# Mixing query-key with the Gram blocks in 32x32 tiles over all 16 sub-arrays

### What is the reference?

```python
h = tok(x) ++ txt                       # patches @ W (768 -> 256), then text: [8, 192, 256]
n = layernorm(h)
q, k, v = (sigmoid(4 * (batchnorm(n @ W.T) * g + b - 1)) for W, g, b in (q, k, v))
qk = heads(q * k) * 16 ** -0.5          # per head [n, 16]
vv = einsum("bhnd,bhne->bhde", v, v)    # Gram block of each batch and head, 16 x 16
att = einsum("bhnd,bhde->bhne", qk, vv) # the mixing
h = h + att @ Wp.T + bp
n = layernorm(h)
h = h + (layernorm(gelu(n @ ternary(W_fc).T)) * ln_w + ln_b) @ ternary(W_proj).T
```

### Which lines change?

Each chunk of 128 features is four blocks of 32 features, two heads each, so only the four 32x32 blocks on the diagonal of a Gram matrix hold something. The mixing now takes these blocks alone. For turn r = 0 to 3 (the batch's number modulo 4), block i of the features goes to the output block (i + r) modulo 4, so that the 16 products of four batches lie on 16 different sub-arrays. The result of a turn therefore comes out with its feature blocks rotated. The projection weights are loaded in four copies, one rotated for each turn, and the tokens are renumbered so that a turn's tokens (one image tile and two text tiles, 384 columns) stand together. A bank holds 384 columns of one chunk and turn; there are eight evictions of 384 columns where there were six of 512. The mixing of a chunk is issued as a whole, and no projection stands between. The splitting of the projection weights covers 2048 columns, in two steps on VectorE, and its place in the queues of ScalarE and VectorE is another. VectorE multiplies query and key of the second image chunk, which GpSimd did before. The load of the projection weights waits for the image embedding, since it lands in other memory, and the text is loaded to strided tiles. The feed-forward part goes through the tiles in the new order.

```diff
-            def mix(c, group):
-
-                what = ("mix", c, group)
-                bank = claim(what)
+            def mix(c):
+
+                banks = [claim(("mix", c, turn)) for turn in range(TURNS)]
                 qk = act_qkv[:, qkv_index(Q, c), :]
...
-                for i, b in enumerate(batches):
-                    last = pe.matmul(bank[:, width * i:width * (i + 1)], gram[:, c, b, :],
-                                     qk[:, first + width * i:first + width * (i + 1)], start=True, stop=True)
-                last.then_inc(bank_full[BANK[what]], 1)
+                def blocks(group, width, first, batch):
+                    for turn in range(TURNS):
+                        for i in range(TURNS):
+                            rows = slice(BLOCK * i, BLOCK * (i + 1))
+                            j = (i + turn) % TURNS
+                            last[turn] = pe.matmul(
+                                banks[turn][BLOCK * j:BLOCK * (j + 1), P * group + first:P * group + first + width],
+                                gram[rows, c, batch + turn, BLOCK * i:BLOCK * (i + 1)],
+                                qk[rows, GROUP * group + P * turn + first:GROUP * group + P * turn + first + width],
+                                start=True, stop=True)
+
+                last = {}
+                pe.wait_ge(gram_ready, 2 * c + 1)
+                pe.wait_ge(qk_text_ready, 2 * c + 1)
+                blocks(1, TEXT_TOKENS, 0, 0)
+                pe.wait_ge(gram_ready, 2 * c + 2)
+                pe.wait_ge(qk_text_ready, 2 * c + 2)
+                blocks(2, TEXT_TOKENS, 0, TURNS)
+                pe.wait_ge(qk_image_ready[c], 1)
+                for half in range(2):
+                    blocks(0, IMAGE_TOKENS, IMAGE_TOKENS * half, TURNS * half)
+                for turn in range(TURNS):
+                    last[turn].then_inc(bank_full[BANK[("mix", c, turn)]], 1)
...
-            for group in (first, second):
-                for c in range(DIM_CHUNKS):
-                    mix(c, group)
-            mix(0, image)
-            proj_group(0)
-            mix(1, image)
-            proj_group(1)
-            proj_group(2, (0,))
+            for c in range(DIM_CHUNKS):
+                mix(c)
+            pe.wait_ge(w_proj_lo_ready, 2)
+            for pair in range(5):
+                proj(pair)
             x2T_group(0)
-            proj_group(2, (1,))
+            proj(5)
...
+            def w_proj_low(turns):
+                dve.wait_ge(w_proj_hi_ready, 1)
+                dve.tensor_tensor(w_proj_lo[:, turns, :, :], w_proj[:, turns, :, :],
+                                  w_proj_hi[:, turns, :, :].bitcast(fp32), ALU.subtract).then_inc(w_proj_lo_ready, 1)
+
             qkv_statistics(Q, 1, first)
+            w_proj_low(slice(0, 2))
             qkv_statistics(Q, 1, second)
+            query_key(0, first)
+            query_key(0, second)
             qkv_statistics(Q, 1, image)
             qkv_affine(Q, 1)
-            query_key(0, first)
             qkv_affine_end(Q, 1)
-            query_key(0, second)
             gram_scaled(0, 0)
             gram_scaled(0, 1)
             query_key(1, first)
             gram_scaled(1, 0)
+            gram_scaled(1, 1)
             query_key(1, second)
-            gram_scaled(1, 1)
-            att_lo(0, 0, first)
+            query_key(1, image)
+            for c, turn in MIX_ORDER[:3]:
+                att_lo(c, turn)
+            w_proj_low(slice(2, 4))
+            for c, turn in MIX_ORDER[3:]:
+                att_lo(c, turn)
             ternary_down(1)
...
-            residual(0)
+            for pair in range(2):
+                residual(pair)
             second_norm(0)
```

More of the change, by code:

```diff
@@ L34 @@
 GROUPS = TILES // GROUP_TILES
+TURNS = 4
+BLOCK = P // TURNS
 DIM_CHUNKS = DIM // P
@@ L99, in bank_uses, with proj @@
             use(("gram", c, half), ((1, 5), (2, 3))[c][half])
[L101 to L109, removed]
+    for c in range(DIM_CHUNKS):
+        for turn in range(TURNS):
+            use(("mix", c, turn), ((1, 4, 5, 2), (0, 6, 7, 3))[c][turn])
+    def proj(pair, bank):
+        use(("proj", 2 * pair), bank)
@@ L110, in x2T, with up, gT @@
+    def x2T(s, banks):
         for k, bank in enumerate(banks):
[L111 to L116, removed]
+            use(("x2T", k, s), bank)
+    def up(s, i):
+        use(("up", GROUP_TILES * s + i), 2 * (i % 2))
+    def gT(s, i, bank=4):
         for c in (2 * i, 2 * i + 1):
-            use(("gT", c, group), bank + c % 2)
-    use(("mix", 0, image), 2)
-    proj(first, 0, 1)
@@ L122, in bank_uses @@
[L122 to L132, removed]
-    use(("rows",), 5)
[L134 to L138, removed]
+            use(("gT", c, s), bank + c % 2)
+    for pair, bank in enumerate((1, 0, 4, 6, 5)):
+        proj(pair, bank)
+    x2T(0, (2, 3))
+    proj(5, 7)
+    use(("ffn_rows",), 4)
@@ L139, in bank_uses @@
+    up(0, 0)
+    use(("rows",), 5)
+    up(0, 1)
+    x2T(1, (6, 7))
+    up(0, 2)
+    up(0, 3)
+    up(1, 0)
     for i in range(GROUP_TILES):
-        gT(first, i, (4, 6, 6, 4)[i])
+        gT(0, i, (4, 6, 6, 4)[i])
         if i + 1 < GROUP_TILES:
-            up(second, i + 1)
+            up(1, i + 1)
         if i == 1:
-            x2T(image, (4, 5))
-    up(image, 0)
+            x2T(2, (4, 5))
+    up(2, 0)
     for i in range(GROUP_TILES):
-        gT(second, i)
+        gT(1, i)
         if i + 1 < GROUP_TILES:
-            up(image, i + 1)
-        use(("down", GROUP_TILES * first + i), 6 + i % 2)
@@ L152, in bank_uses @@
-    gT(image, 0)
+            up(2, i + 1)
+        use(("down", i), 6 + i % 2)
+    gT(2, 0)
     for i in range(GROUP_TILES):
         if i + 1 < GROUP_TILES:
-            gT(image, i + 1, (0, 4, 0)[i])
-        use(("down", GROUP_TILES * second + i), (6, 7, 2, 3)[i])
+            gT(2, i + 1, (0, 4, 0)[i])
+        use(("down", GROUP_TILES + i), (6, 7, 2, 3)[i])
     for i in range(GROUP_TILES):
-        use(("down", GROUP_TILES * image + i), (6, 7, 4, 5)[i])
+        use(("down", 2 * GROUP_TILES + i), (6, 7, 4, 5)[i])
@@ L205, in block @@
         gram, _, after = place("gram", [P, DIM_CHUNKS, BATCHES, P], fp32, after)
[L206 to L207 removed]
+        w_qkv, at_w_qkv, after = place("w_qkv", [P, DIM_CHUNKS, 3 * DIM], fp32, after)
+        assert after <= at_g + 2 * GROUP_TILES * HIDDEN * floats
         w_qkv_hi, _, _ = place("w_qkv_hi", [P, DIM_CHUNKS, 3 * DIM], fp32r)
         w_qkv_lo, _, _ = place("w_qkv_lo", [P, DIM_CHUNKS, 3 * DIM], fp32r)
[L210 to L211 removed]
+        w_proj_hi, _, _ = place("w_proj_hi", [P, TURNS, DIM_CHUNKS, DIM], fp32r)
+        w_proj_lo, _, _ = place("w_proj_lo", [P, TURNS, DIM_CHUNKS, DIM], fp32r, at_w_qkv)
         w_up, _, _ = place("w_up", [P, DIM_CHUNKS * HIDDEN])
@@ L216, in block @@
         up_abs, _, after = place("up_abs", [P, DIM_CHUNKS * HIDDEN], fp32, at_x2T)
-        down_abs, _, _ = place("down_abs", [P, HIDDEN_CHUNKS * DIM], fp32, after)
+        down_abs, _, after = place("down_abs", [P, HIDDEN_CHUNKS * DIM], fp32, after)
+        w_proj, _, _ = place("w_proj", [P, TURNS, DIM_CHUNKS, DIM], fp32, after)
         squares, _, _ = place("squares", [P, 2 * P])
@@ L261, in block, with ffn_tiles, span @@
         order = GROUP_ORDER
+        MIX_ORDER = ((0, 0), (0, 1), (1, 0), (0, 2), (1, 1), (0, 3), (1, 2), (1, 3))
         def tiles_of(group):
-            return range(GROUP_TILES * group, GROUP_TILES * (group + 1))
+            return range(group, TILES, GROUPS)
+        def ffn_tiles(s):
+            return range(GROUP_TILES * s, GROUP_TILES * (s + 1))
+        def span(layer, group):
+            return slice(group, TILES, GROUPS) if layer == 0 else slice(GROUP_TILES * group, GROUP_TILES * (group + 1))
         nth, BANK, BEFORE = {}, {}, {}
@@ L307, in block @@
         value_ready, gram_ready = sem("value_ready"), sem("gram_ready")
-        qk_text_ready, qk_image_ready = sem("qk_text_ready"), sem("qk_image_ready")
+        qk_text_ready = sem("qk_text_ready")
+        qk_image_ready = [sem(f"qk_image_ready_c{c}") for c in range(DIM_CHUNKS)]
         att_hi_ready, att_lo_ready = sem("att_hi_ready"), sem("att_lo_ready")
@@ L334, in was_read @@
             if kind == "x2T":
[L335 to L336 removed]
+                k, s = at
+                return xT_lo_ready, DIM_CHUNKS * (GROUPS + s) + k + 1
             if kind == "embed":
@@ L397, in _ @@
             sp.dma_start(w_down[:, :], w_down_in).then_inc(w_down_loaded, 16)
-            sp.dma_start(w_proj[:, :, :], w_proj_in).then_inc(w_proj_loaded, 16)
+            sp.wait_ge(embed_ready, IMAGE_TILES)
+            sp.dma_start(w_proj[:, :, :, :], w_proj_in).then_inc(w_proj_loaded, 16)
             sp.dma_start(proj_bias[:, :], proj_bias_in.partition_broadcast(P)).then_inc(proj_bias_loaded, 16)
-            for n, t in enumerate(final_order):
-                sp.wait_ge(final_ready, n + 1)
+            for t in range(TILES):
+                sp.wait_ge(final_ready, t + 1)
```

(131 more changed lines are left out.)

81 lines of the change are left out of this document (34 added, 47 removed).

### Where does the old version spend its time?

How to read it: one execution, slowest core, us unless ns; L and a number is a source line. 1 busy time by engine, 2 the same in 40 slices (tenths; PEclk the granted TensorE clock), 3 DMA queues, 4 the chain that set the end, 5 groups by cost and what they waited for, 6 DMA issues and landing times.

```text
span 133.4 us, 2251 instructions
## 1 busy us (share of the span) xinstructions
PE 128.6 (96%) x838; PEld 114.0 (85%) x838; DVE 106.7 (80%) x252; ACT 66.9 (50%) x98; POOL 48.5 (36%) x65
## 2 busy tenths in 40 slices
PE   6999999999999989999999999999999999999991
PEld 6877888887888869999997688888798999999991
DVE  0059988898979789894999989999889869995721
ACT  3000486996996636750132475888666445650000
POOL 1006030029210142994303099049894981020000
DMA  4999990000000000000000000000001101112122
GB/s 153 285 394 397 422 375 28 0 2 0 0 0 0 2 5 0 0 0 5 0 0 0 0 2 0 5 0 0 0 7 39 39 0 39 44 39 79 45 77 79
DMA packets 4299, 8.55 MB, mean 64 GB/s; under 512 B 576, under 2 KB 2624, under 8 KB 4032
## 3 DMA queue, kind: packets, MB, share of 16 engines
q1 hardware_dynamic: 4288, 8.41, 17.2%
HBM read 6.83 MB, written 1.57 MB: 63 GB/s over the span
## 4 chain that ended last, share of the span: by engine, by line
PE 71%; DVE 12%; DMA 6%; ACT 2%; POOL 2%; issue 2%; SPq 2%; POOLq 0%; DVEq 0%
PE psum L417 24%; PE psum L516 8%; PE psum L517 8%; PE psum L423 8%; DMA embed<-embed_in 6%; PE psum L487 5%; DVE bn_stats L917 5%; PE psum L545 4%; PE psum L433 4%; PE psum L448 3%; PE psum L464 3%; POOL bn_rstd L810 2%; DVE up_sign L933 2%; PE psum L468 2%; ACT act_qkv L688 2%
## 5 line engine op out<-in xcount | busy, mean ns | idle before, releaser
L417 PE MATMUL psum<-down_sign,gT_hi 128*128 128x256 f32 x96 | 23.6, 286 | 0.0
L417 PE MATMUL psum<-down_sign,gT_lo 128*128 128x256 f32 x96 | 23.3, 283 | 0.0
L516 PE MATMUL psum<-up_sign,x2T_hi 128*128 128x512 f32 x48 | 19.6, 408 | 0.0
L718 ACT ACTIVATE gT_hi<-psum,columns 128x512 fp32r<-128x512 f32 x24 | 15.1, 688 | 8.1 <-PE psum L423 8.1
L517 PE MATMUL psum<-up_sign,x2T_low 128*128 128x512 f32 x48 | 18.8, 392 | 0.0
L417 PEld LDWEIGHTS psum<-down_sign,gT_lo 128*128 128x128 f32 x96 | 18.4, 191 | 0.1
L417 PEld LDWEIGHTS psum<-down_sign,gT_hi 128*128 128x128 f32 x96 | 18.3, 191 | 0.1
L1005 DVE SCALAR_TENSOR_TENSOR gT_lo<-psum,columns,gT_hi 128x512 fp32r<-128x512 f32 x24 | 16.8, 742 | 1.9 <-ACT gT_hi L718 1.9
L713 ACT ACTIVATE g<-psum 128x1024 f32<-128x1024 f32 x12 | 12.3, 1027 | 10.0 <-PE psum L517 8.7
L805 POOL TENSOR_TENSOR norm_rstd<-norm_var,minus_half 128x4 f32<-128x4 f32 x6 | 6.3, 1051 | 28.3 <-DVE norm_var L892 28.3
L688 ACT ACTIVATE act_qkv<-psum,bn_shift,bn_slope 128x512 f32<-128x512 f32 x18 | 12.7, 787 | 5.0 <-DVE bn_shift L951 5.0
(11 more groups left out here) (91 smaller groups left out, 259.1 us busy)
## 6 DMA issues: line engine op xcount, KB each, us to landing
embed<-embed_in SPq DMA_DIRECT2D x6, 384.0 KB, 7.5
out<-h SPq DMA_DIRECT2D x12, 128.0 KB, 1.7
h<-text_in SPq DMA_DIRECT2D x2, 512.0 KB, 7.0
w_up<-w_up_in SPq DMA_DIRECT2D x1, 1024.0 KB, 10.0
w_down<-w_down_in SPq DMA_DIRECT2D x1, 1024.0 KB, 12.0
w_qkv<-w_qkv_in SPq DMA_DIRECT2D x1, 512.0 KB, 8.8
w_qkv<-w_qkv_in SPq DMA_DIRECT2D x1, 256.0 KB, 8.1
w_proj<-w_proj_in SPq DMA_DIRECT2D x1, 256.0 KB, 12.1
```

The source lines that it names most:

```text
L417: last = pe.matmul(dst, stationary, moving, start=(i == 0), stop=(i == len(pairs) - 1))
L516: pe.matmul(bank, x2T_hi[:, k, at], w, start=(k == 0), stop=False)
L718: act.activation(gT_hi[s % 2][:, c, :], full(("gT", c, order[s])), ACT.Copy, scale=ln_w[:, c:c + 1])\
```

### How fast was the old version?

| | before |
|---|---|
| time, median of 3 runs | 135.15 us (134.89 to 135.3) |
| profiled execution | 135.17 us, of which the span shown is 133.4 us |
| PE (TensorE matmul) busy | 128.6 us, 96%, 838 instructions |
| PEld (weight load) busy | 114.0 us, 85% |
| DVE (VectorE) busy | 106.7 us, 80% |
| ACT (ScalarE) busy | 66.9 us, 50% |
| POOL (GpSimd) busy | 48.5 us, 36% |
| chain that ended last | PE 71%, DVE 12%, DMA 6% |
| granted TensorE clock | 1.0 |

### Did it help?

Change in run time: +3.5%.

The kernel after takes 139.56 us (139.18 to 140.46, four runs) beside 135.19 us before on the same chip: ratio 1.035, 95% interval 1.0315 to 1.0386, so 3.5% slower. I had predicted 135.9 us with a range up to 138.9: the right side, but outside the range. The profiled execution after has a span of 138.7 us (133.4 before); it is the longest of its four, 140.46 us. So lengths inside a trace say more than times on its clock.

A forecast was written before the change was run, and what follows sets the result against it. VectorE's work in a row was to bound the kernel: mixing ends near 57.2 us, first up-projection 14.4 us later near 71.6 as before, feed-forward unchanged, plus 0.7 us. Forecast 135.9 us, range 134.0 to 138.9.

The forecast's parts named there:

- the right side: Whole kernel: slower than before, chance 0.55, against faster 0.28 and within 0.3% 0.17.
- The saving on TensorE mostly turns into waits on VectorE: TensorE's mixing: the 4 to 5 us saved is mostly turned into waits on VectorE, which splits four times the projection weights.
- The tiled mixing takes 2 to 3 us and saves 4 to 5: TensorE's mixing: 256 records take 2 to 3 us in all instead of about 7.1, with sixteen blocks on different sub-arrays.
- From the end of the mixing to the first up-projection it takes 14.4 us: Behind the mixing: VectorE's work in one row starts the first up-projection about 14.4 us later, near 71.6, as before.
- The mixing ends near 57.2 us: End of TensorE's mixing: near 57.2 us, after the last query-key image operand is ready near 56.5.
- the last query-key operand: VectorE before the mixing's end: ready near 56.5 us, after the last shift, four gram scalings and three products.
- The last shift: VectorE, last query chunk: slides from 50.87 to about 52.3 us.
- the last product: VectorE's query-key products: three at 0.6 to 0.7 us, one of them taken over from GpSimd.
- The 0.7 us allowed for sharing with GpSimd and for the strided text: Added to the total: 0.7 us for sharing with GpSimd's bias additions and for text landing in strided rows.

### Why was the prediction right on the side and wrong on the size?

The main cause of the loss is VectorE: it got more work, put ahead of what TensorE waits for. With VectorE's order alone put back (the last query statistics first, both weight splits in VectorE's own wait for the mixing) the kernel took 136.33 us beside 134.62 before the change, a ratio of 1.0137 where the change has 1.035: 2.1 of 3.5 per cent, or 2.9 us, came back. TensorE's clock is part of this: it fell to half while TensorE waited for VectorE, and stayed up with VectorE's order put back; where idle products alone kept it up, 1.1 us came back. What is left goes along with extra work on VectorE: with the mixing's wait for a bank and TensorE's wait behind the mixing repaired too, the kernel stayed at 136.41 us, and VectorE had no idle time from the last shift (the batch norm's offset for the last query chunk, at 50.3 us) to the normalising.

**The saving on TensorE mostly turns into waits on VectorE: right.** Before, TensorE ran without a gap from the Gram products to the first up-projection; after, it waits 2.29 us for a Gram scaling and 2.06 us for a weight split, both VectorE's. The Trainium skill, "TensorEngine Tiling (Array Packing)", section "PSUM Bottleneck", warns that tiling quickens TensorE but not the emptying of PSUM, which can then be the limit. The trace agrees that VectorE is the limit once TensorE is quicker, though not by the emptying alone: eight low halves of about 0.5 us stand behind the mixing where six of 0.68 stood, 3.9 us against 3.8, and what was added is the weight split and the products.

**The tiled mixing takes 2 to 3 us and saves 4 to 5: somewhat too good.** The records took 2.7 and 1.1 us, 3.8 in all, or 15 ns each, against 7.1 us before, and a pause of 1.61 us between them takes half of the 3.3 us saved. With the blocks of 128x128 put back in the new order the kernel took 142.7 us, about 3 us more than with the tiles, but those blocks ran partly at half clock, 9.0 us instead of 7.1. So the tiling is worth something; the order around it loses more.

**From the end of the mixing to the first up-projection it takes 14.4 us: right but for the clock.** It took 15.6 us (61.4 to 77.0). With idle products in TensorE's waits, and so at full clock, it took 14.2 (59.9 to 74.1).

**"The mixing ends near 57.2 us": this is the step that failed.** The prediction let the last query-key operand, ready near 56.5 us, decide the end. The mixing ended at about 61.4, four microseconds later, and everything behind it moved along. Two things that the sum did not have make this up: it began at 56.03, and 3.8 us of records and a pause of 1.61 us give 61.4. First, I overlooked the start gate: the first chunk's mixing asks for bank 2, which holds the second chunk's Gram product until VectorE has scaled it at about 55.7. The mixing began at 56.03, with both chunks' records still to come. With that bank exchanged for another the kernel took 137.82 us, ratio 1.0232, 1.6 us less. Second, TensorE paused for 1.61 us after 183 of the 256 records. With nine products put ahead of the mixing the pause came after 174 records, which ties it to a place in the program and not to an operand; the likeliest reason is that TensorE had run out of loaded instructions. The Trainium skill, "Runtime: NRT & Kernel Launch", section "Instruction fetch mechanics", says instructions are fetched in blocks of 16 KiB, 256 of them. The packets of 16 KB in the trace agree with the block size. The Trainium skill, in the same section, also calls the cost of crossing a block mostly hidden; if the pause is such a crossing, it isn't hidden here, 1.0 to 1.6 us, and the measurement decides.

The operand itself was mis-sized too, but did not hold TensorE up. The last shift began at 52.59, near the forecast 52.3, and took 0.58 us instead of 0.22; the last product took 1.22 us instead of 0.6 to 0.7, as the last one before the change had already (1.24). So the operand came at 58.03 instead of 56.5. TensorE first needed it behind the pause, which ended at 60.37.

**The clock: not in the prediction at all.** The granted clock fell from 2.4 to 1.2 GHz near 61.5 us, behind idle stretches of 2.3 and 1.6 us with the mixing between them, and stayed there until 68.3. From the first to the last of the projection's first sixty records it took 9.29 us; with VectorE's order put back, at full clock, 7.14. With idle products in TensorE's waits the clock stayed up and the kernel took 138.24 us (ratio 1.0266), about 1.1 us less; by the traces 1.4 us of the 2.1 lay on the path, and the rest only turned into a wait for VectorE.

The 0.7 us allowed for sharing with GpSimd and for the strided text stands on no measurement, and no run takes either alone. The repairs overlap: separately they give back 1.1 us (idle products), 1.6 (bank) and 2.9 (VectorE's order), the three together 2.8.

What stays open is the last 1.8 us between the repaired kernel and the one before. By the traces, VectorE has 3.6 us more work from the last shift on: both weight splits (2.6 us; before, one of 0.6 stood ahead of this stretch), one more query-key product (four take 3.2 us, three took 2.6) and a longer shift (0.6 instead of 0.2). It had 2.2 us of waits to put this in. From the last shift to the first low half of the normalised tokens it takes 20.8 us in the repaired kernel and 19.8 before, so about 1.0 us of the 1.8 lies there. A run without the extra copies of the weights wasn't made, and the rest is not accounted for.

### What carries over to other kernels?

When a change quickens an engine whose neighbour hands it every operand, add up the neighbour's work in a row from the last shared wait on, with the new pieces in it; if it has less idle time than it gets new work, the saving is gone. New side work belongs in the neighbour's own waits, not ahead of what the other engine waits for. Before claiming all banks at once, look at who holds each of them last, and when many small instructions replace few large ones, look for pauses in the issue and for a lower clock behind them.

### What did the runs show of the hardware?

- TensorE can pause at a fixed place of the program, though no operand is missing: 1.0 to 1.6 us behind record 183 of the tiled mixing in five kernels, behind record 174 in the one with nine products ahead, and not at all with 64 records of 128x128. In the two traces where this was read, one 16 KB packet of an instruction queue moves about 2 us before TensorE resumes. That instructions had run out is the likeliest reading; it was not tested by itself.
- 32x32 blocks on different sub-arrays go 15 ns a record, where records of 128x128 went every 112 ns and those of two row halves (64x128) every 68 ns.
- Behind waits on TensorE the granted clock fell to half (1.2 GHz), but not always and not at once. With the same wait of 2.29 us before the mixing it fell near 56 us in two kernels (0.56 and 0.66 from 55 to 60 us) and near 61.5 us in another, which waited 2.06 us more behind the mixing. With waits of 0.83 and 0.39 us, a pause of 1.13 us and the same 2.06 us behind the mixing it fell near 61.5 us too. With a wait of 1.30 us, a pause of 1.61 us and 1.02 us behind the mixing it stayed up (0.997 over the run). It came back after 3 to 10 us.
